# One register load for 25 blocks instead of one for each block, in the sums over the count matrix of a graph network

## The chip, the cores and the metric

The kernel runs on one NeuronCore of one Trainium2 chip. The metric is the device time of one execution in microseconds, the median of several runs. TensorE is the matrix engine (its LDWEIGHTS are listed as PEld), VectorE is DVE, ScalarE is ACT, GpSimd is POOL, and SyncE (SP) issues most of the DMA transfers.
## The reference

A graph with 12,500 nodes and 400,000 edges, sorted by destination, goes through an edge-conditioned network in two passes, and then through three layers of graph convolution:

```
def gcn_layer(h, W, b):
    h = h @ W
    msg = norm[:, None] * h[row]
    agg = segment_sum(msg, col, num_segments=N)
    return agg + b
h = relu(gcn_layer(x, W1, b1))      # 16 -> 64
h = relu(gcn_layer(h, W2, b2))      # 64 -> 64
out = gcn_layer(h, W3, b3)          # 64 -> 16
```

`row` and `col` are the sources and destinations of the edges, with a loop at each node. Layer norms with a residual stand after the first network and after the convolutions. The change concerns only the `segment_sum` of the three convolution layers.

## The kernel before

The edges are cut into 800 blocks of 500 (`NGB`). Since they are sorted by destination, the destinations of a block lie in a window of 20 nodes (`WA`) that starts at the block's first node; these first nodes are kept as 800 integers in one row of SBUF, `k["block_i"]`. Earlier stages have written a count matrix to DRAM: for each block, how many edges lead from each of the 12,500 sources to each of the 20 places of its window. The sources lie as 125 partitions by 100 columns (`NA`).

`block_sums` (line 1931) does a layer's sum with that matrix, and runs three times, for layers 0, 1 and 2. It goes over 32 chunks (`NCK`) of 25 blocks (`CG`); a chunk has 25 x 20 = 500 columns, one PSUM bank. `over_pairs` writes out the first two chunks with constants and puts the other 30 into a hardware loop with two chunks in a turn, so that addresses and semaphore values there are register expressions. Three engines take part:

- SyncE loads the counts of a chunk in four quarters (`QUARTERS`), one transfer each, into a ring of four buffers (line 1956). A quarter's buffer is asked for anew when TensorE has used it (`used`).
- TensorE multiplies the node terms with the counts (line 1977, weights of 64 columns at alternating halves of the array; in layer 1 also line 1972, weights of 128 columns), 25 columns of sources for each quarter, and adds all 100 up in one of two banks. Before a chunk it waits on `added` until VectorE has done with the bank's chunk, two chunks earlier.
- VectorE adds the bank's 25 pieces of 128 x 20 to `aggT` (node sums, 128 rows by node) at the window of each block (line 1993). For each block it reads the first node into a register with `value_load` (line 1988), which also bounds the value with an assertion, waits on `used` at the first block of a chunk (line 1990), and waits on `added` for the addition before it, since windows overlap (lines 1991 and 77).

Each engine works through its instructions in order. The stages before and after a layer (`first_norm`, `gcn_nodes`, `last_norm`) use `aggT` and are separated from it by a barrier at the end of the `Scope` (line 136).

The prediction also looks at another place, in `send_count_pass`, where SyncE reads five first nodes at once and takes them one by one, with one transfer for each (lines 889 to 894):

```
if t == 0:
    sp.load(firsts, k["tile_i"][0:1, bass.ds(g * T, T)])
first = sp.snap(firsts[t], min_val=0, max_val=N - WY)
```

and at SyncE's `value_load` of a single one in `send_again_pass` (line 1250).

Of the kernel before, what the change touches and what calls it, by code (L numbers as in the profile page):

```python
# [16 lines left out]
N = 12500  # L17
# [24 lines left out]
QA, TA, WA = 125, 4, 20  # L42
# [3 lines left out]
CG = 25  # L46
# [27 lines left out]
def at_least(eng, sem, value):  # L74

    if not isinstance(value, int) or value > 0:
        eng.wait_ge(sem, value)
# [1853 lines left out]
def block_sums(nc, d, k, layer):  # L1931

    agg = k["aggT"]
    rows = P
    with Scope(nc, f"dense{layer}") as c:
        ring = c.sb("ring", [P, QUARTERS, QW], I16)
        bank = c.banks()
        loaded = [c.sem(f"loaded{i}") for i in range(QUARTERS)]
        asked, turn, used, added = (c.sem(x) for x in ("asked", "turn", "used", "added"))

        def over_pairs(eng, step):
            for i in range(2):
                step(0, i)
            with eng.Fori(1, NCK // 2) as s:
                for i in range(2):
                    step(s, i)

        with nc.Block() as block:
            @block.sync
            def _(sp):  # L1950
                def step(s, i):
                    chunk = s * 2 + i
                    for q in range(QUARTERS):
                        at_least(sp, used, (chunk - 1) * QUARTERS + q + 1)
                        sp.sem_inc(asked, 1)
                        sp.dma_start(ring[:, q, :], d["counts"][:, q, bass.ds(chunk * (CG // SUB), CG // SUB), :].rearrange("p u n -> p (u n)")
                                     ).then_inc(loaded[q], 16)
                over_pairs(sp, step)

            @block.tensor  # L1960
            def _(pe):
                def step(s, i):
                    chunk = s * 2 + i
                    at_least(pe, added, (chunk - 1) * CG)
                    for q in range(QUARTERS):
                        pe.wait_ge(loaded[q], 16 * (chunk + 1))
                        pe.sem_inc(turn, 1)
                        counts = ring[:, q, :].bitcast(FP8).rearrange("p (u a n) -> p u a n", u=CG // SUB, n=SUB * WA)
                        nodes = range(q * (NA // QUARTERS), (q + 1) * (NA // QUARTERS))
                        if layer == 1:  # L1970
                            for a, node in enumerate(nodes):
                                nc.tensor.matmul(bank[i][:, 0:CW], k["terms"][:, node, 0:P], counts[0:NP, :, a, :], start=(node == 0), stop=False,  # L1972
                                                 skip_group_check=True)
                        for a, node in enumerate(nodes):
                            left = k["terms"][:, node, P:P + SIDE] if layer == 1 else k["terms"][:, node, 0:SIDE]
                            side = node % 2 * SIDE
                            mm = nc.tensor.matmul(bank[i][side:side + SIDE, 0:CW], left, counts[0:NP, :, a, :], start=(node < 2 and layer != 1),  # L1977
                                                  stop=(node >= NA - 2), skip_group_check=(layer == 1))
                        mm.then_inc(used, 1)
                over_pairs(pe, step)  # L1980

            @block.vector
            def _(v):
                def step(s, i):
                    chunk = s * 2 + i
                    for b in range(CG):
                        g = chunk * CG + b
                        base = v.value_load(k["block_i"][0:1, bass.ds(g, 1)], min_val=0, max_val=N - WA)
                        if b == 0:
                            v.wait_ge(used, (chunk + 1) * QUARTERS)  # L1990
                        at_least(v, added, g)
                        nodes = agg[0:rows, bass.ds(base, WA)]
                        nc.vector.tensor_tensor(nodes, nodes, bank[i][0:rows, b * WA:(b + 1) * WA], ALU.add).then_inc(added, 1)  # L1993
                over_pairs(v, step)

# [631 lines left out]
```

## Time and profile before

| | |
|---|---|
| median of 3 runs | 13050.34 us (13050.32 to 13052.34) |
| the profiled execution | 13049.63 us, of which the span 13047.7 us |
| busy share: TensorE / VectorE / ScalarE / GpSimd | 72% / 67% / 29% / 48% |
| HBM over the span | 111 GB/s |
| dense sums, layer 0 | 9992.2 to 10764.8 us of the span |
| dense sums, layer 1 | 10906.3 to 11989.1 us |
| dense sums, layer 2 | 12209.0 to 12973.4 us |

The shares are means over the whole span, of which the dense sums are the last fifth. Busy time counts only work of the engine itself. "Idle before" is the time for which an engine stood before an instruction, with what the profile takes for its end; "issue" means that nothing it shows was waited for. [...] Times in the rows count from the start of the span, in us.

### The profile page before, as it was taken

The page shows a single profiled execution, that of the slowest core. Times are in us where ns is not written, and L with a number is a line of the kernel's source. Part 1 is how long each engine was busy: PE and PEld are TensorE (multiplying, and loading weights), DVE is VectorE, ACT ScalarE, POOL GpSimd, SP SyncE. Part 2 cuts the span into 40 slices and gives each one's busy share as a digit, 9 for nine tenths or more (in the row PEclk, how much of TensorE's full clock was granted, in tenths as well). Part 3 has the DMA queues.
Part 4 walks back from the last instruction along what each step waited for, and adds up shares of the span by engine and source line. Part 5 has one row for each costly group of instructions (what it writes and reads, how often), then busy time and mean ns, then how long its engine had stood idle before and what let it go on. Part 6 is the DMA issues. An engine that isn't in the chain of part 4 may idle for free. (4 is left out here: it accounts for less than half of the span.)

```text
span 13047.7 us, 240819 instructions
## 1 busy us (share of the span) xinstructions
PE 9354.9 (72%) x53568; PEld 5308.0 (41%) x53568; DVE 8694.8 (67%) x20030; ACT 3754.5 (29%) x10332; POOL 6265.3 (48%) x6290
## 2 busy tenths in 40 slices
PE   0776676776677755588889999998834547998655
PEld 0444444444444444344444444444433224444423
DVE  5388888888888889899987676667686113111211
ACT  0355555555555530133332333233200000000000
POOL 0077777777777740377777777777700000000000
PEclk9988888888888876788875555555556778998776
DMA  3733333333333333222221111111134653553464
GB/s 127 192 95 97 96 97 93 97 97 96 97 97 97 93 108 111 67 75 75 77 62 44 43 44 44 43 44 43 40 131 182 265 235 131 194 196 118 184 271 180
DMA packets 1116005, 1460.04 MB, mean 112 GB/s; under 512 B 476529, under 2 KB 949850, under 8 KB 1061388
## 3 DMA queue, kind: packets, MB, share of 16 engines
q1 hardware_dynamic: 912710, 1365.28, 31.6%
q0 software_dynamic: 202624, 88.67, 3.1%
q14 instruction: 599, 4.91, 0.1%
q8 instruction: 72, 1.18, 0.0%
HBM read 1078.67 MB, written 374.33 MB: 111 GB/s over the span
## 5 line engine op out<-in xcount | busy, mean ns | idle before, releaser
L923 POOL DMA_INDIRECT table<-send_msg,send_idx x3125 | 3092.5, 990 | 1046.7 <-issue 900.5
L1288 POOL DMA_INDIRECT table<-send_msg,send_idx x3125 | 3065.0, 981 | 1051.7 <-issue 791.9
L961 PE MATMUL send_joined<-send_hot_k,send_hot_p 125*125 125x500 bf16 x5000 | 1423.0, 436 | 1185.7 <-ACT send_stage L1033 708.7
L1333 PE MATMUL send_joined<-fc_w,send_hT 49*128 49x320 f32 x6250 | 1977.9, 682 | 94.6 <-DVE send_prod L1489 93.3
L1993 DVE TENSOR_TENSOR aggT<-aggT,dense_bank 128x20 f32 x2400 | 422.7, 176 | 2202.1 <-DVE aggT L1993 1508.3
L1500 DVE TENSOR_REDUCE send_msg<-send_prod 128x32 f32<-128x640 f32 x1250 | 1225.6, 981 | 783.9 <-DMA table<-send_msg,send_idx 783.9
L1977 PE MATMUL dense_bank<-dense_ring,terms 125*64 125x500 fp8e4 x9600 | 1199.7, 409 | 648.0 <-DVE aggT L1993 618.7
L961 PEld LDWEIGHTS send_joined<-send_hot_k,send_hot_p 125*125 125x125 bf16 x5000 | 746.0, 158 | 1912.0 <-issue 1682.0
L1489 DVE TENSOR_TENSOR send_prod<-send_joined,send_xrow 128x640 f32<-128x640 f32 (+2 forms) x1430 | 1261.0, 882 | 125.9 <-issue 79.9
L1103 DVE TENSOR_SCALAR send_hot_k<-iota_k,send_keys 125x1000 bf16<-125x1000 f16 x2500 | 1271.1, 551 | 0.0
L1333 PEld LDWEIGHTS send_joined<-fc_w,send_hT 49*128 49x128 f32 x6250 | 1006.4, 285 | 631.0 <-issue 432.2
L1977 PEld LDWEIGHTS dense_bank<-dense_ring,terms 125*64 125x64 bf16 x9600 | 632.2, 119 | 1207.7 <-issue 868.4
L1373 ACT ACTIVATE send_hT<-send_bank,fc_b 128x384 f32<-128x384 f32 x625 | 363.2, 581 | 2405.9 <-PE send_bank L1303 2395.7
L1033 ACT ACTIVATE send_stage<-send_joined 125x1000 int16<-125x1000 f32 x625 | 633.1, 1013 | 1258.7 <-DMA counts<-send_stage 965.2
L1117 DVE TENSOR_TENSOR send_prod<-send_joined,send_hot_w 128x320 f32<-128x320 f32 x1250 | 656.7, 564 | 468.9 <-PE send_joined L948 468.9
L1303 PE MATMUL send_bank<-send_ea,fc_w 128*128 128x384 f32 x1250 | 884.1, 804 | 71.2 <-DMA send_win<-between_terms 67.6
L1008 ACT ACTIVATE send_off_key<-iota_b,key 128x100 f32<-128x100 f32 x3125 | 896.9, 365 | 23.9 <-POOL send_stage L914 23.9
L1702 PE MATMUL bucket_bank<-bucket_planes,bucket_hot 128*128 128x96 bf16 (+1 forms) x7000 | 414.6, 235 | 575.5 <-DVE bucket_planes L1687 570.7
L948 PE MATMUL send_joined<-send_prods,send_hT 49*128 49x160 f32 x6250 | 730.6, 336 | 0.0
L1972 PE MATMUL dense_bank<-dense_ring,terms 125*128 125x500 fp8e4 x3200 | 698.5, 375 | 9.0 <-DMA dense_ring<-counts 9.0
L1126 DVE TENSOR_REDUCE send_msg<-send_prod 128x40 f32<-128x320 f32 x1250 | 697.9, 558 | 0.0
L948 PEld LDWEIGHTS send_joined<-send_prods,send_hT 49*128 49x128 f32 x6250 | 573.1, 202 | 281.3 <-issue 280.0
(301 smaller groups left out, 11656.0 us busy)
## 6 DMA issues: line engine op xcount, KB each, us to landing
dense_ring<-counts SPq DMA_DIRECT2D x384, 1562.5 KB
counts<-send_stage SPq DMA_DIRECT2D x160, 1250.0 KB, 5.9
bucket_planes<-table SPq DMA_DIRECT2D x200, 560.0 KB
table<-send_msg,send_idx POOLq DMA_INDIRECT x6250
send_prods<-products SPq DMA_DIRECT2D x3125, 30.6 KB
send_ea<-in_ea_t SPq DMA_DIRECT2D x1250, 72.0 KB
send_ea<-in_ea_t SPq DMA_DIRECT2D x1250, 48.0 KB
products<-products_stage SPq DMA_DIRECT2D x50, 937.5 KB
```

The lines of the kernel that those rows point to most:

```text
L923: pool.indirect_dma_start(rows, bass.IndirectOffsetOnAxis(ap=idx[:, slot, t:t + 1], axis=0), msg[:, slot, t, at:msgw], None).then_inc(land ...
L948: nc.tensor.matmul(joined[:, (odd + j) % 2 * 2 + t % 2, t // 2 * wide:(t // 2 + 1) * wide], hT[own, slot, t // 2 * P:(t // 2 + 1) * P], pr ...
L961: mm = nc.tensor.matmul(block_ps[:, half, :], hot_p[:, half_slot, t, 0:QA], hot_k[:, half_slot, t, half * HALF:(half + 1) * HALF], start=( ...
L1008: ins = nc.scalar.activation(off_key[:, t, :], k["iota_b"][:, :], ACT.Abs, bias=k["key"][:, bass.ds(g * T + t, 1)])
L1103: return nc.vector.tensor_scalar(hot_k[:, (odd + j) % 2, t, :], k["iota_k"][:, :], keys[0:QA, odd, col:col + 1], keys[0:QA, odd, SUB * TA ...
L1288: pool.indirect_dma_start(rows, bass.IndirectOffsetOnAxis(ap=idx[:, slot, t:t + 1], axis=0), msg[:, slot, t, :], None).then_inc(landed[slo ...
L1303: nc.tensor.matmul(h_ps[:, 0:UP * P], w1[:, :], ea[:, slot, :], start=True, stop=True).then_inc(h_made, 1)
L1333: nc.tensor.matmul(joined[:, t % 4 if narrow(s, odd) else t, 0:nin * nout], hT[own, slot, t // 2 * P:(t // 2 + 1) * P], w2[own, :], start= ...
L1489: mm = nc.vector.tensor_tensor(prod[:, lot, :, :], joined[:, first:first + lot.stop - lot.start, 0:nin * nout].rearrange("p t (o i) -> p t ...
L1500: nc.vector.tensor_reduce(msg[:, slot, LOTS[n], :], prod[:, LOTS[n], :, :], AX.X, ALU.add).then_inc(sums, 1)
L1972: nc.tensor.matmul(bank[i][:, 0:CW], k["terms"][:, node, 0:P], counts[0:NP, :, a, :], start=(node == 0), stop=False, skip_group_check=True)
L1977: mm = nc.tensor.matmul(bank[i][side:side + SIDE, 0:CW], left, counts[0:NP, :, a, :], start=(node < 2 and layer != 1), stop=(node >= NA - ...
```

## The change

`firsts` is a list of 25 registers of VectorE, made once for each layer. At the head of a chunk one instruction loads the 25 first nodes of the chunk's blocks into them. For each block the value is then taken from its register with `snap`, with the same bounds; no load from SBUF stands there. The waits, the addition and its address are as before. TensorE's and SyncE's programs are unchanged.

```diff
                 def step(s, i):
                     chunk = s * 2 + i
+                    v.load(firsts, k["block_i"][0:1, bass.ds(chunk * CG, CG)])
                     for b in range(CG):
                         g = chunk * CG + b
-                        base = v.value_load(k["block_i"][0:1, bass.ds(g, 1)], min_val=0, max_val=N - WA)
+                        base = v.snap(firsts[b], min_val=0, max_val=N - WA)
                         if b == 0:
                             v.wait_ge(used, (chunk + 1) * QUARTERS)
                         at_least(v, added, g)
                         nodes = agg[0:rows, bass.ds(base, WA)]
                         nc.vector.tensor_tensor(nodes, nodes, bank[i][0:rows, b * WA:(b + 1) * WA], ALU.add).then_inc(added, 1)
+                firsts = [v.alloc_register(f"dense{layer}_first{b}") for b in range(CG)]
                 over_pairs(v, step)
```

## Rows read from the trace of the kernel before

**Rows 1.** Busy time by stretch: layers 0, 1 and 2.
```profile
core 0: us, PE busy (x) PEld busy (x) DVE busy (x) ACT busy (x) POOL busy (x), PEclk, DMA share, GB/s
9992.20:10764.80 772.60, 415.17 (x3200) 228.36 (x3200) 140.92 (x800) 0.00 (x0) 0.00 (x0) 0.75 0.65 266
10906.30:11987.00 1080.70, 1055.79 (x6400) 480.27 (x6400) 140.35 (x797) 0.00 (x0) 0.00 (x0) 0.99 0.51 190
12209.00:12973.00 764.00, 409.71 (x3200) 226.58 (x3200) 140.75 (x799) 0.00 (x0) 0.00 (x0) 0.77 0.66 269
```

**Rows 2.** Waits in layer 0: total us, times, longest us.
```profile
DVE aggT L1993 <- DVE aggT L1993: 497.4, 740, 1.0
...
PE dense_bank L1977 <- DVE aggT L1993: 311.4, 30, 13.5
...
PE dense_bank L1977 <- DMA dense_ring<-counts: 13.9, 6, 9.1
```

**Rows 3.** Timeline of layer 0, in the loop: start, duration.
```profile
10504.46 13.24 PE L1977 MATMUL dense_bank<-dense_ring,terms 125*64 125x500 fp8e4 x100 [13.42 <-DVE aggT L1993]
...
10506.72 0.18 DVE L1993 TENSOR_TENSOR aggT<-aggT,dense_bank 128x20 f32 x1 [0.67 <-DVE aggT L1993]
...
10522.38 0.18 DVE L1993 TENSOR_TENSOR aggT<-aggT,dense_bank 128x20 f32 x1 [1.02 <-issue]
...
10530.49 0.17 DVE L1993 TENSOR_TENSOR aggT<-aggT,dense_bank 128x20 f32 x1 [4.53 <-issue]
```

**Rows 4.** Lines 1988 and 1993 from 10055 to 10700: ns min/median/max.
```profile
L1988 DVEq FUSED_REGOPS  x1342: 64/190/190, 10055.0 to 10699.9; - x192
L1988 DVEq SEQ_ASSERT  x677: 23/23/23, 10055.6 to 10699.2; - x170
L1988 DVEq TENSOR_LOAD <-block_i x677: 298/300/333, 10055.8 to 10699.5; - x170
...
L1993 DVEq FUSED_REGOPS  x677: 46/46/46, 10055.6 to 10699.3; - x170
```

**Rows 5.** Timeline of VectorE in the first chunk of layer 0.
```profile
10015.58 0.18 DVE L1993 TENSOR_TENSOR aggT<-aggT,dense_bank 128x20 f32 x1 [0.58 <-DVE aggT L1993]
```

**Rows 6.** SyncE's queue, lines 889, 890 and 1250: ns min/median/max.
```profile
L889 SPq TENSOR_LOAD <-tile_i x625: 686/1237/2139, 620.7 to 4718.9; - x157
...
L890 SPq FUSED_REGOPS  x2980: 44/47/61, 622.1 to 4721.7; - x199
...
L1250 SPq TENSOR_LOAD <-base_i x625: 283/434/954, 5373.6 to 9417.7; - x157
```

**Rows 7.** The chain that ended last, linked operations in the last stage.
```profile
13029.97 0.02 issue
```

**Rows 8.** Timeline of TensorE at the head of layers 0 and 2.
```profile
10011.01 2.90 PE L1977 MATMUL dense_bank<-dense_ring,terms 125*64 125x500 fp8e4 x25 [1.46 <-DMA dense_ring<-counts]
...
10026.00 2.90 PE L1977 MATMUL dense_bank<-dense_ring,terms 125*64 125x500 fp8e4 x25 [0.85 <-DMA dense_ring<-counts]
...
12226.77 2.90 PE L1977 MATMUL dense_bank<-dense_ring,terms 125*64 125x500 fp8e4 x25 [0.88 <-DMA dense_ring<-counts]
...
12242.40 2.90 PE L1977 MATMUL dense_bank<-dense_ring,terms 125*64 125x500 fp8e4 x25 [0.87 <-DMA dense_ring<-counts]
```

**Rows 9.** Busy time by stretch, head of layer 0, columns as in the first group.
```profile
10010.00:10020.00 10.00, 7.29 (x65) 4.39 (x67) 1.41 (x8) 0.00 (x0) 0.00 (x0) 1.00 1.02 431
...
10026.00:10033.00 7.00, 2.98 (x27) 1.76 (x29) 1.58 (x9) 0.00 (x0) 0.00 (x0) 0.91 1.00 423
```

**Rows 10.** Timeline at the ends of layers 0, 1 and 2.
```profile
10764.57 0.18 DVE L1993 TENSOR_TENSOR aggT<-aggT,dense_bank 128x20 f32 x1 [0.67 <-DVE aggT L1993]
...
11968.44 0.17 DVE L1993 TENSOR_TENSOR aggT<-aggT,dense_bank 128x20 f32 x1 [12.24 <-PE dense_bank L1977]
...
11988.95 0.17 DVE L1993 TENSOR_TENSOR aggT<-aggT,dense_bank 128x20 f32 x1 [0.67 <-DVE aggT L1993]
...
12973.22 0.18 DVE L1993 TENSOR_TENSOR aggT<-aggT,dense_bank 128x20 f32 x1 [0.67 <-DVE aggT L1993]
```

## The prediction

> **What bounds the kernel now.** The change touches only the dense sums, so I first looked for their three stretches in the trace. The busy time by stretch [rows 1] gives 772.6 us for layer 0, 1080.7 for layer 1 and 764.0 for layer 2, and says what is not full: in layers 0 and 2 TensorE is busy 415 and 410 us, VectorE 141, the DMA engines 65%; in layer 1 TensorE is busy 1056 of 1081 us. So layer 1 is TensorE's. For layer 0 the waits [rows 2] name who holds it: TensorE waited 311.4 us for VectorE's additions (it may begin a chunk only when the additions of the chunk before the last one are done) and 13.9 us for the counts; VectorE waited 497.4 us for "itself". An engine that is 18% busy and waits for itself is held by its instruction stream.
>
> The timeline [rows 3] shows this: an addition takes 0.18 us after 0.67 us of nothing, so one in 0.85 us. About once in twenty there is a longer hole of 1.02 us (0.35 extra), and once in each turn of the loop (two chunks) one of 4.5 us (3.9 extra), which I take for the jump back. Check: 50 x 0.85 + 3.9 + 3 x 0.35 + 0.14 = 47.6 us for two chunks. TensorE works 13.24 us on the chunk there, after it had stood for 13.42 us.
>
> [...] I take 0.26 between 0.20 and 0.305: 6.5 us for a chunk instead of 21.3.
>
> **What it adds.** One load of 25 registers in a chunk. No such load is in the trace. The nearest rows are SP's [rows 6]: one register 283 ns at least, 434 in the median; five registers 686 and 1237. That is 101 ns for a further register by the least values and 201 by the medians, so 300 + 24 x 101 = 2.7 us, or 5.1 us. SP issues transfers between its loads and its times have two humps; VectorE issues none and its 677 loads lie between 298 and 333 ns, so I take the lower, 3 us. The bounds are 0.3 us (one price for an instruction) and 25 x 300 = 7.5 us (nothing saved by bundling); SP's longest, 2139/5, would make 10.7.
> [...]
>
> VectorE's queue then needs, for two chunks, 2 x (6.5 + 3) + 3.9 + 1.2 = about 24 us, if the hole at the jump stays (it may shrink with the shorter loop; I count nothing for that).
>
> **What is late next.** The counts. At the head of layer 0, when TensorE wasn't yet held by VectorE, each quarter of 25 matmuls waited for its transfer: groups of 2.90 us begin every 3.75 us [rows 8]; in layer 2 (15.63 us for four) every 3.91. The DMA engines were then at 100% and moved 423 to 431 GB/s [rows 9]; a quarter has 1.6 MB, which is 3.75 us. So the floor is 15.0 to 15.6 us for a chunk; I take 3.8 for a quarter, 15.2 for a chunk, 30.4 for two. VectorE's 24 lies under it. [...] Four transfers stand in the ring, so DMA is not starved by a late hand-back of one quarter.
>
> **The sum.** Layer 0: the fourth quarter starts at 10011.01; 124 more at 3.8 make 471.2; then 2.90 for the last quarter, 0.14 to the first addition, 24 x 0.26 + 0.18 = 6.4 for the last chunk: 10491.7 instead of 10764.75 [rows 10]. **273 us** less. Layer 2 in the same way from 12226.77: 12707.4 instead of 12973.40: **266 us** less. Layer 1: TensorE goes on without a stop and holds it, the load lies in VectorE's wait of 12 us; only the last chunk's additions stand free, 20.7 us from 11968.44 [rows 10], and become 6.4: **14 us** less. What follows each layer starts after its last addition, so all of it counts: 553 us. The profiled execution took 13049.63 us (span 13047.7, 1.9 around it), 0.7 below the median of 13050.34. 13050 - 553 = **12497 us**. With 3.75 for every quarter and 0.20 for an addition it is 281 + 274 + 16 = 571, so 12480.
>
> **Rivals.**
> 1. *VectorE stays the bound*, because a register of the load costs as much as a load. Two chunks reach 30.4 us when the load is 6.2 us, 247 ns for a register, and SP's median of 1237/5 is just that. Against it: SP's 686. At 7.5 us two chunks are 33.1: 16 x 2.7 x 2 layers = 86 more, 12583; with 0.305 for an addition 35.4 and 12657. At SP's longest, 10.7 us, 39.5: 12788. TensorE would still show waits for VectorE.
> 2. *The assertion stays* in the new form: 0.29 more for an addition, 0.55, two chunks 38.6 us, 12760. Against it: SP's rows of 47 ns.
> 3. *The transfers don't hold 426 GB/s* for 480 us; the rows show it for some 30 us at a time. If the rate sank by a sixth, to 355, a quarter would need 4.5 us and each layer 89 more than in my sum: 12675. For it: no row shows a long full stretch. Against: the rate didn't sag within [rows 9].
> [...]
> 4. *Slower than before.* The one mechanism: the load of 25 registers is at the head of the chunk, and in layers 0 and 2 nothing covers it if VectorE is late. It eats the whole gain from (47.6 - 5 - 13)/2 = 14.8 us on, 592 ns a register; at 20 us two chunks are 58 and the time is near 13380. No row has half of that (SP's longest is 428 ns a register).
>
> **Chances.** The forecast (counts bind layers 0 and 2) 0.72, 12480 to 12530; VectorE by the load 0.16; the assertion 0.03; the slower transfers 0.06; slower than before 0.03. The range 12470 to 12650 takes in the first, most of the second and leaves out about 0.15. A measurement of this kernel can tell 0.2% (26 us) from no change. Faster 0.96, same 0.01, slower 0.03.
>
> **What would show it.** One TENSOR_LOAD for a chunk, 96 in all, of 2.7 to 5 us; additions 0.20 to 0.31 us apart; TensorE's waits in layer 0 moved from VectorE to the counts; groups of 25 matmuls every 3.75 to 3.9 us through the whole layer; the DMA share near 1.0 and some 420 GB/s; layer 1 about 1066 us. It would be wrong if additions stand 0.5 us or more apart (something other than the load and assertion held the queue), if the load is over 6 us, or if quarters come more than 4 us apart with the DMA engines full.

## The result, and the profile after

| | before | after |
|---|---|---|
| median | 13050.91 us (4 runs) | 12491.83 us (4 runs, 12486.88 to 12495.14) |
| layer 0, first transfer issued to end of last addition | 772.6 us | 495.7 us |
| layer 1 | 1082.8 us | 1070.9 us |
| layer 2 | 764.0 us | 495.9 us |

The ratio is 0.9571, with a 95% interval of 0.9555 to 0.9588: 559 us less. The forecast was 12497. The three layers give 276.9 + 11.9 + 268.1 = 557 of the 563 us by which the two profiled spans differ (13047.7 and 12484.7); the other 6 lie in the stages outside, 3.8 of them before layer 0 begins.

Busy time by stretch, layers 0, 1 and 2 of the changed kernel; the columns are those of [rows 1]:

```profile
9988.36:10484.10 495.74, 372.74 (x3200) 215.66 (x3200) 140.83 (x800) 0.00 (x0) 0.00 (x0) 0.99 0.98 413
10624.88:11695.80 1070.92, 1056.93 (x6400) 480.52 (x6400) 140.85 (x800) 0.00 (x0) 0.00 (x0) 0.99 0.52 191
11914.80:12410.70 495.90, 373.48 (x3200) 216.04 (x3200) 140.80 (x800) 0.00 (x0) 0.00 (x0) 0.99 0.98 413
```

VectorE's busy time is the same as in [rows 1], 141 us: what went was never counted as busy. The DMA share of layers 0 and 2 rose from 0.65 to 0.98, and TensorE's granted clock (a share of its full one) from 0.75 to 0.99: from half of the time at 0.50 to nearly all of it at 1.00. TensorE's own busy time fell from 415 to 373 us. By the starts in the trace, 721 of layer 0's 3200 matmuls began at 0.50 in the kernel before and came 0.204 us apart in the mean, the others 0.104; in the changed kernel 18 began at 0.50.

The waits in layer 0, against [rows 2]:

```profile
DVE aggT L1994 <- PE dense_bank L1977: 252.0, 32, 23.5
...
PE dense_bank L1977 <- DMA dense_ring<-counts: 118.0, 127, 9.2
...
DVE aggT L1994 <- DVE aggT L1994: 3.4, 17, 0.4
```

TensorE no longer waits for VectorE at all (it was 311.4 us) but 127 times for a quarter of the counts; VectorE's waits for itself are gone (497.4 to 3.4). The additions do still wait for one another; what is left of that wait, some 0.13 us each time, is too short for this view to count.

The timeline of two chunks in the loop of layer 0, against [rows 3]:

```profile
10206.65 3.86 DVE L1994 TENSOR_TENSOR aggT<-aggT,dense_bank 128x20 f32 x13 [7.26 <-PE dense_bank L1977]
10207.34 2.90 PE L1977 MATMUL dense_bank<-dense_ring,terms 125*64 125x500 fp8e4 x25 [0.82 <-DMA dense_ring<-counts]
10210.66 3.56 DVE L1994 TENSOR_TENSOR aggT<-aggT,dense_bank 128x20 f32 x12 [0.15 <-DVE aggT L1994]
10211.11 2.90 PE L1977 MATMUL dense_bank<-dense_ring,terms 125*64 125x500 fp8e4 x25 [0.87 <-DMA dense_ring<-counts]
10214.85 2.90 PE L1977 MATMUL dense_bank<-dense_ring,terms 125*64 125x500 fp8e4 x25 [0.84 <-DMA dense_ring<-counts]
10218.59 2.90 PE L1977 MATMUL dense_bank<-dense_ring,terms 125*64 125x500 fp8e4 x25 [0.83 <-DMA dense_ring<-counts]
10221.63 7.72 DVE L1994 TENSOR_TENSOR aggT<-aggT,dense_bank 128x20 f32 x25 [7.41 <-PE dense_bank L1977]
...
10236.62 3.87 DVE L1994 TENSOR_TENSOR aggT<-aggT,dense_bank 128x20 f32 x13 [7.27 <-PE dense_bank L1977]
```

Quarters begin every 3.75 us, as at the head of the layer in [rows 8], and two chunks take 10236.62 - 10206.65 = 30.0 us instead of 47.6. The merged rows also give the additions' pace: the first of 13 additions begins 3.86 - 0.18 us before the last one, so (3.86 - 0.18)/12 = 0.307 us, and 0.31 over the whole layer. VectorE stands 7.3 to 7.4 us in each chunk; its queue fills 5.6 of them with the load:

```profile
L1986 DVEq TENSOR_LOAD <-block_i x96: 1846/5604/5643, 9987.9 to 12395.8; - x96
```

(min/median/max in ns). Two different durations stand in that row, and the single loads say which chunk has which:

```profile
L1986 DVEq TENSOR_LOAD <-block_i x1: 1872/1872/1872, 10063.8 to 10063.8; - x1
L1986 DVEq TENSOR_LOAD <-block_i x1: 5621/5621/5621, 10079.3 to 10079.3; - x1
L1986 DVEq TENSOR_LOAD <-block_i x1: 5611/5611/5611, 10094.6 to 10094.6; - x1
L1986 DVEq TENSOR_LOAD <-block_i x1: 5620/5620/5620, 10109.4 to 10109.4; - x1
```

Each fourth load took a third of the others' time. Chunk c begins at byte 100 c of the row, and the quick load at 10063.8 us is that of chunk 4. Taken by chunk over the three layers, the 24 loads of chunks 0, 4, 8 to 28 took 1846 to 1881 ns and the 72 others 5586 to 5643. The quick ones begin at a multiple of 16 bytes, counted from the row's start; chunks 2, 6, 10 and so on begin 8 bytes behind one and took 5592 to 5643. [Rows 6] have the same two humps: five registers are 20 bytes, so the loads of groups 0, 4, 8 and so on begin at a multiple of 16. Taken one by one in that trace, these 157 of SyncE's 625 loads have 693 ns in the median, and those of the three other kinds 1238 to 1247; so SyncE's minimum (686) and median (1237 ns) belong to two kinds of load, not to a quiet and a busy one.

### The profile page after: what moved, and what is told of

Same layout as the page of the kernel before. It is cut to its first block and busy times, and to the rows that moved or that the text cites. A ratio compares the mean times of both kernels' runs of the same rounds, so it can differ in the third digit from the quotient of the medians.

```text
span 12484.7 us, 233865 instructions
## 1 busy us (share of the span) xinstructions
PE 9233.6 (74%) x53568; PEld 5263.7 (42%) x53568; DVE 8691.6 (70%) x20030; ACT 3755.3 (30%) x10332; POOL 6270.9 (50%) x6290
## 3 DMA queue, kind: packets, MB, share of 16 engines
q8 instruction: 72, 1.18, 0.0%
## 5 line engine op out<-in xcount | busy, mean ns | idle before, releaser
L1977 PE MATMUL dense_bank<-dense_ring,terms 125*64 125x500 fp8e4 x9600 | 1121.0, 376 | 235.8 <-DMA dense_ring<-counts 235.8
```

## The experiments

Theory A below is that VectorE's queue is a sum of instruction times, that it was the bound of layers 0 and 2, and that the transfers are the bound now. "Before" ran beside each experiment on the same chip, between 13048.7 and 13057.8 us, and the ratios are against it; the times of single layers are from the profiled execution of each kernel.

**The parts of the change one by one.** First, a load for each block, but no assertion:

```diff
-                    v.load(firsts, k["block_i"][0:1, bass.ds(chunk * CG, CG)])
                     for b in range(CG):
                         g = chunk * CG + b
+                        v.load(firsts[b:b + 1], k["block_i"][0:1, bass.ds(g, 1)])
                         base = v.snap(firsts[b], min_val=0, max_val=N - WA)
```

> One part of the change alone: each block keeps a load of its own (25 loads of one register in a chunk), but the bounding assertion and its 190 ns of register arithmetic are gone. Theory A (VectorE's queue is a sum of instruction times): an addition is 64 + 300 + 46 ns and four instructions of 37 ns, 0.56 us, up to 0.65 if taking the value is an instruction of its own; two chunks 28 to 32.5 us and about 5 us of holes, so 33 to 37 us against the 30 us that the transfers need: VectorE still bound, 12590 to 12730 us. Theory B (only the loads' latency mattered, the assertion ran beside it): 13050 us.

Measured: 12605.4 us, ratio 0.9659 (0.9631 to 0.9687). The queue's rows of lines 1988 and 1989, and VectorE's timeline:

```profile
L1988 DVEq TENSOR_LOAD <-block_i x2400: 297/304/332, 9993.6 to 12524.9; - x185
L1988 DVEq FUSED_REGOPS  x2205: 64/64/71, 10046.3 to 12524.8; - x184
L1989 DVEq MOVE  x2310: 36/36/43, 9994.0 to 12525.3; - x193
```
```profile
10209.08 0.17 DVE L1994 TENSOR_TENSOR aggT<-aggT,dense_bank 128x20 f32 x1 [0.46 <-DVE aggT L1994]
10209.72 0.17 DVE L1994 TENSOR_TENSOR aggT<-aggT,dense_bank 128x20 f32 x1 [0.47 <-DVE aggT L1994]
```

64 + 304 + 36 + 46 and five instructions of 38 ns are 0.64 us, the pace of the timeline. The time is near the lower end of theory A's 12590 to 12730, because the 5 us of holes that I had counted for two chunks weren't there (more on this below). So the 25 loads alone, without the assertion, still leave VectorE the bound, by a little: layer 0 takes 545.6 us, 50 more than with the whole change.

Second, the one load for the chunk, but an assertion for each value:

```diff
-                        base = v.snap(firsts[b], min_val=0, max_val=N - WA)
+                        base = v.snap(firsts[b])
+                        base = nc.s_assert_within(base, 0, N - WA)
```

> The other part alone: one load of 25 registers in a chunk, but each value is bounded by an assertion again. Theory A: an addition is 0.30 + 0.19 + 0.02 + 2 x 0.037 = 0.58 us, a chunk 14.6 + 0.4 + 4.7 (load, mean of 5.6 three times and 1.9 once) = 19.7 us, two chunks 39.5 to 44 us with the holes: 12800 to 12950 us. Theory B (assertion runs beside): as the changed kernel, 12492 us.

Measured: 12716.3 us, ratio 0.9744 (0.9716 to 0.9772), so theory B falls, and the time is 84 us under theory A's range. I had counted 51 ns for taking the value and 190 for the bounds; they are one instruction here:

```profile
L1989 DVEq FUSED_REGOPS  x2400: 233/234/243, 9994.2 to 12642.2; - x185
L1990 DVEq SEQ_ASSERT  x2400: 23/23/39, 9994.5 to 12642.4; - x185
```
```profile
L77 DVEq ALU_OP  x5: 40/40/40, 10200.9 to 10203.0; - x5
```

234 + 23 + 40 (the value that the wait needs) + 46 for the address and five of 37 are 0.53 us, and that is the pace:

```profile
10211.81 0.17 DVE L1995 TENSOR_TENSOR aggT<-aggT,dense_bank 128x20 f32 x1 [0.35 <-DVE aggT L1995]
10212.34 0.17 DVE L1995 TENSOR_TENSOR aggT<-aggT,dense_bank 128x20 f32 x1 [0.36 <-DVE aggT L1995]
10218.67 0.17 DVE L1995 TENSOR_TENSOR aggT<-aggT,dense_bank 128x20 f32 x1 [6.16 <-PE dense_bank L1977]
```

The hole of 6.16 us at the chunk's head is the load of 5.6, now bare because VectorE is late. Layer 0 takes 607.8 us. Neither half of the change reaches the transfers' 496 us alone.

**The small term.** The change in layer 1 alone:

> The change in layer 1 alone; layers 0 and 2 as before. Theory A: TensorE bounds layer 1, so only the last chunk's additions are shorter, 20.7 us to 7.6: 13 us less than before, about 13038 us. Rival (the additions also held TensorE in layer 1): more than 30 us less.

Measured: 13046.8 us against 13057.8, ratio 0.9992 (0.9981 to 1.0004), which as a time tells nothing. In the trace, layer 1 takes 1069.7 us instead of 1082.8, 13.1 less, and the last chunk's additions 7.55 us instead of 20.7:

```profile
11966.72 7.55 DVE L1996 TENSOR_TENSOR aggT<-aggT,dense_bank 128x20 f32 x25 [25.22 <-PE dense_bank L1977]
```

**Alignment, and what is spare.** Rows of 28 places for each chunk, so that all of them begin at a multiple of 16 bytes:

```diff
+ROOM = 28
...
-nc.vector.tensor_copy(k["block_i"][:, :], first[:, :])
+nc.vector.tensor_copy(k["block_i"][:, :].rearrange("o (c n) -> o c n", n=ROOM)[:, :, 0:CG],
+                      first[:, :].rearrange("o (c n) -> o c n", n=CG))
...
-v.load(firsts, k["block_i"][0:1, bass.ds(chunk * CG, CG)])
+v.load(firsts, k["block_i"][0:1, bass.ds(chunk * ROOM, CG)])
...
-... "block_i": sb("block_i", [1, NGB], I32), ...
+... "block_i": sb("block_i", [1, NCK * ROOM], I32), ...
```

The changed kernel ran beside it:

> The changed kernel once more, to stand beside the next ones on the same chip: 12492 us, within 5.

> The first nodes lie in rows of 28 places for each chunk, so that the 25 registers of every chunk begin at a multiple of 16 bytes; nothing else is changed. Theory A (a load of registers is fast, 1.86 us, where its first byte is so aligned, and 5.6 us elsewhere, as each fourth chunk of the changed kernel hints): all 96 loads take 1.85 us; the time stays at 12492 us within 5, since the transfers bind and the load stood in a wait. Rival for the loads (the fast one in four has another cause, the position in the loop or what the queue did before): loads of 5.6 us remain. Rival for the time (the load held additions, and so TensorE): some 3.7 us less for each of 48 chunks of layers 0 and 2, 12310 us.

Measured: 12497.4 us for the changed kernel (ratio 0.9574, 0.9558 to 0.9590) and 12500.3 for the aligned one (0.9577, 0.9561 to 0.9593): the same. Both are 5 to 8 us above the 12492 expected, just outside the 5 us allowed. But all loads are now quick:

```profile
L1987 DVEq TENSOR_LOAD <-block_i x96: 1842/1857/1880, 9999.3 to 12409.6; - x96
```

So the place in the row, by itself, made the difference (nothing else was changed, and chunks now begin 112 bytes apart, each at a multiple of 16), and a load of 1.85 us instead of 5.60 left the time as it was while it lay in the wait. How near its edge it lies I meant to learn by issuing it twice, and first did that in a way that failed:

> The load of 25 registers is issued twice in each chunk. Theory A: in the changed kernel the load stands in VectorE's wait for the counts, with about 1.6 us to spare; twice it takes 11.2 us in three chunks of four and 3.7 in the fourth, so four chunks need 3 x 19.3 + 11.8 = 69.8 us against 60 us of transfers. VectorE becomes the bound in layers 0 and 2: 8 x 9.8 x 2 = 157 us more, about 12650 us. Rival (loads of the same row overlap or the load is hidden further): 12492 us.

> Aligned rows as in the run before it, and the load issued twice in each chunk. Theory A: 3.7 us of loads and 8.1 of the rest is under 15 us, so 12492 us within 5, where the unaligned load issued twice costs about 157 us. Rival (not the load's time but its place at the head of the chunk costs): about as slow as the unaligned double load.

Measured: 12497.2 us (0.9576, 0.9548 to 0.9604) and 12496.8 us (0.9574, 0.9558 to 0.9590). Neither says anything: both traces hold 96 loads, not 192. The second load into the same registers made the first one useless, and I take it that one was dropped when the program was built; the traces show only that it is missing. The next pair uses two sets of registers, both read:

```diff
+if layer == 1:
+    for part in range(0, CG, 5):
+        v.load(firsts[part:part + 5], k["block_i"][0:1, bass.ds(chunk * CG + part, 5)])
+else:
     v.load(firsts, k["block_i"][0:1, bass.ds(chunk * CG, CG)])
+if layer == 0:
+    v.load(again, k["block_i"][0:1, bass.ds(chunk * CG, CG)])
...
-base = v.snap(firsts[b], min_val=0, max_val=N - WA)
+base = v.snap((again if layer == 0 and b >= CG // 2 else firsts)[b], min_val=0, max_val=N - WA)
```

> Two things in one kernel, read by layer. Layer 0: two loads of 25 registers in a chunk into two sets of registers, of which the first half of the blocks uses the one and the second half the other, so that none of them can be dropped. Theory A: three chunks of four need 8.1 + 11.2 us of VectorE and the fourth 8.1 + 3.7, 69.8 us against 60 of transfers: layer 0 takes 8 x 9.8 = 78 us more than the changed kernel's 496, 574 us. Rival (the load is hidden further): 496 us. Layer 1: five loads of five registers instead of one of 25, in TensorE's shadow. Theory A (a load is quick where it begins at a multiple of 16 bytes): one load of five in four is quick as on SyncE's queue, the others take about 0.30 + 4 x 0.22 = 1.2 us; layer 1 takes as long as before this. In all about 12570 us.

> The same with rows of 28 places for each chunk. Theory A: the two loads of a chunk in layer 0 take 3.7 us, and 11.8 us of VectorE lie under 15 us: layer 0 stays at 496 us, where the kernel without aligned rows takes 574. Rival (not the load's time but a second one at the head of the chunk costs): about 574 too. In all 12492 us within 8.

Measured: 12571.7 us (ratio 0.9633, 0.9605 to 0.9661) without aligned rows, 12492.9 us (0.9573, 0.9545 to 0.9601) with them. Layer 0 takes 575.7 us (574 expected) and 496.1 us (496 expected). VectorE's timeline without alignment shows two bare loads, 11.5 us, and in one chunk of four 4.4:

```profile
10206.04 3.56 DVE L2000 TENSOR_TENSOR aggT<-aggT,dense_bank 128x20 f32 x12 [11.51 <-issue]
...
10218.01 7.74 DVE L2000 TENSOR_TENSOR aggT<-aggT,dense_bank 128x20 f32 x25 [4.39 <-issue]
10237.26 3.55 DVE L2000 TENSOR_TENSOR aggT<-aggT,dense_bank 128x20 f32 x12 [11.52 <-issue]
...
10256.74 7.72 DVE L2000 TENSOR_TENSOR aggT<-aggT,dense_bank 128x20 f32 x25 [11.90 <-issue]
```

This pair puts a price on the alignment where VectorE is late: 80 us in one layer. Its layer 1 gives the price of a load of five registers:

```profile
L1988 DVEq TENSOR_LOAD <-block_i x160: 592/1181/1209, 10703.9 to 11745.5; - x160
```

Each fourth of these loads, at bytes 0, 80, 160 and so on of the row, took 592 to 600 ns and the others 1179 to 1209. In layer 1 of the kernel with aligned rows the first and the last of a chunk's five loads, at 0 and 80 bytes from its start, took 589 to 600 ns, and the three between them, at 20, 40 and 60, 1180 to 1233.

**What binds now.** The loop's transfers made shorter, three fifths of each quarter; the rest of the buffer keeps the counts of an earlier chunk:

```diff
+subs = CG // SUB if isinstance(s, int) else 3
-sp.dma_start(ring[:, q, :], d["counts"][:, q, bass.ds(chunk * (CG // SUB), CG // SUB), :].rearrange("p u n -> p (u n)")
+sp.dma_start(ring[:, q, 0:subs * (QW * SUB // CG)], d["counts"][:, q, bass.ds(chunk * (CG // SUB), subs), :].rearrange("p u n -> p (u n)")
              ).then_inc(loaded[q], 16)
```

> The changed kernel with shorter transfers: in the loop each quarter loads three of its five fifths of the counts (2.25 us at the same rate instead of 3.75), so two fifths of the counts are those of an earlier chunk; all matmuls and additions are still done. Theory A (the transfers bind layers 0 and 2 now, VectorE is next with 12.8 us for a chunk in the mean, then TensorE with 11.6): four chunks take 51.2 us instead of 60, 2 x 7.5 x 8.8 = 132 us less, 12360 us. Rival (something else than the transfers makes the 15 us, TensorE's or VectorE's): 12492 us.

> The kernel before with the same shorter transfers (two fifths of the counts are those of an earlier chunk). Theory A (VectorE's queue bound it): no change, 13050 us within 10. Rival (transfers held it too): 50 us less or more.

> Aligned rows and the shorter transfers (two fifths of the counts are those of an earlier chunk). Theory A: VectorE needs 8.1 + 1.9 = 10 us for a chunk, transfers 9, TensorE 11.6 to 11.9, which binds: 30 x 3.25 x 2 = 195 us less than the changed kernel, 12297 us. Rival (VectorE binds with 12.8 us whatever the load takes): as the short transfers without alignment, 12360 us.

All three took some 492,000 us. I had forgotten that the kernel tests its sums after layer 0 and, where the test fails, does the rest in a general way; with wrong counts it fails. Their whole times mean nothing, but layer 0 was done as intended and can be read: 429.6 us for the changed kernel with short transfers (495.7 with whole ones; half of the expected 132 us for two layers is 66, and 66 it is), 758.7 for the kernel before (772.6), and 360.7 with aligned rows. In the last one TensorE has no gap in 280 us and bounds the layer:

```profile
10050.00:10330.00 280.00, 280.00 (x2660) 187.05 (x2657) 117.42 (x668) 0.00 (x0) 0.00 (x0) 1.00 0.99 364
```

2660 matmuls in 280 us are 10.5 us for a chunk; I had expected 11.75, four groups of 2.90 us and a little. The 2.90 is the length of a group that stands alone; here, back to back, a group took 2.63. So the layer lost 135 us, not the 98 expected. In the first, unaligned, VectorE binds where the load is slow:

```profile
10204.35 3.55 DVE L1995 TENSOR_TENSOR aggT<-aggT,dense_bank 128x20 f32 x12 [0.15 <-DVE aggT L1995]
10208.15 21.27 PE L1978 MATMUL dense_bank<-dense_ring,terms 125*64 125x500 fp8e4 x200 [2.71 <-DVE aggT L1995]
```

So the order is transfers (15.0 us a chunk), VectorE with unaligned loads (12.8 in the mean of four, by the sum and in the first kernel's timeline), TensorE (10.5). The kernel before lost 13.9 us with shorter transfers where I had said 10 at most for all layers. Its additions did not change; the 14 holes at the jump back did, from between 4.5 and 4.9 us to between 3.7 and 4.0, as here:

```profile
10142.76 0.18 DVE L1994 TENSOR_TENSOR aggT<-aggT,dense_bank 128x20 f32 x1 [3.75 <-issue]
```

Their sum is 13.5 us shorter. TensorE's waits for the counts were 14.7 us there and 13.9 before, so the transfers did not bind.

## Why the prediction was right

- *Layers 0 and 2 are held by VectorE's instruction queue.* Right, and shown by taking its parts away singly: the pace is 0.85 us in the kernel before, 0.64 without the assertion, 0.53 without the loads and 0.31 without both. The sum of the rows plus 37 ns for an instruction (an estimate from [rows 4]: 225 ns over six) gives the first three.
- *An addition takes 0.26 us (0.20 to 0.305).* Mis-sized: it took 0.31, just above the upper end. The last chunk is thus 7.6 us where I had 6.4. The rows of the changed kernel (51 + 46 ns and three instructions) give only 0.21 by the same sum, so the queue is no longer what sets the pace. The starts of the single instructions show what does: it is the wait on the addition before. That wait stands at the instruction which works out the address. An addition starts at 10062.059 us and takes 0.176; the address's instruction starts 0.038 after its end and takes 0.046, and the next addition starts another 0.047 later, 0.307 in all. Over the three layers the address's instruction starts 0.039 us after the end of the addition before it (median of 2397), and 0.14 after the last instruction of the queue; in the kernel before, and in the two kernels with one half of the change, it was the other way round, 0.05 after the queue's and 0.26 to 0.58 after the addition. I had taken 0.02 for this gap from a chain of larger operations, which have no address to work out behind the wait.
- *The load takes 3 us (0.3 to 7.5).* Mis-sized: 5.60 in three chunks of four, 1.85 in the fourth, 4.67 in the mean. I took SyncE's least value and called the median a disturbance; they were aligned and unaligned loads, and my chunk was mostly of the second kind. It had no effect on the time since it lies in a wait. The 5.1 us that SyncE's medians gave were nearer than my choice: 5604/25 = 224 ns for a register, where 3 us are 120. For an aligned row it is 1857/25 = 74.
- *The hole at the jump stays, 3.9 us.* It is gone. Equal waits of 7.3 and 7.4 us in both chunks of a turn don't show it, since a hole could hide in them; the kernels in which VectorE is late do. With two unaligned loads for a chunk (layer 0 of the mixed kernel, above) it stood 11.5 us before the second chunk of a turn and 11.9 before the first, behind the jump: 0.4 us for it. By the prediction's own sum with the measured additions and loads, 2 x (7.7 + 4.7) + 3.9 + 1.2 = 29.9 us, VectorE would have stood at the very edge of the transfers' 30.0, where I had 24. The time would hardly have been another even then, but that VectorE keeps clear of the transfers, at 12.8 us a chunk, was luck: the additions and the load were both mis-sized in the same direction, and the hole, for whose shrinking I had counted nothing, gave it back.
- *The counts bind next, at 3.8 us a quarter.* They do, at 3.75 (the rate at the head of the layer, held for 480 us), which gave back what the longer additions took: 277 and 268 us for layers 0 and 2 where I had 273 and 266. Rival 3 falls: the whole of layer 0, its start and end included, has 413 GB/s.
- *Layer 1 gives 14 us.* It gave 12 to 13.
- *Rival 1, the load.* Closer than it seemed: 5.6 us against the 6.2 from which VectorE would have been late by the prediction's sum (6.9 by what was measured: 15.0 less 8.1 for all but the load). Two such loads in a chunk cost 80 us in layer 0. *Rival 2, the assertion*, had 0.29 us for an addition; alone it costs 0.22. *Rival 4* would have needed a load of 14.8 us. Its argument was misread: "No row has half of that" is not so, since SyncE's longest, 428 ns a register, is over two thirds of the 592 needed (and over half of the 800 at 20 us).
- *TensorE's clock in the short gaps.* Its granted clock was 1.00 over 400 us of gaps of 0.8 to 0.9 us between quarters (the last row below), though the second of [rows 9] has 0.91. Without gaps a chunk took TensorE 10.5 us, so it was not the bound at 15.0.

## What to carry to other kernels

VectorE was busy for 141 of layer 0's 773 us and waited 497 for itself, and its instruction queue was what held it. Where a trace looks like this, list the queue's instructions of one step, add what stands between two of them (here about 37 ns, an estimate from [rows 4] that gave the paces of 0.85, 0.64 and 0.53 us), and compare with the pace before asking what the data work costs. Beside that sum stands a second one, the chain through a wait on the step before, with the instruction that carries the wait in it; here it set the pace, 0.307 us, once the queue's sum was 0.21. When such a step is shortened, look for the bound that is next at a place where the old one did not yet act (here the first two chunks of each layer, with a quarter every 3.75 us), since here it decided the gain; a load of 1.85 us for one of 5.60 gave nothing beyond it (12500.3 against 12497.4 us). Place registers that are loaded together so that they begin at a multiple of 16 bytes of the row: that made the load of 25 one of 1.85 us instead of 5.60, and with two such loads in a chunk, which made VectorE late, it was worth 80 us in one layer. And make sure that a doubled instruction is still there in the trace before its run is read: where the kernel asks for 192 loads, the traces of the first two such runs hold 96.

## What the runs showed of the hardware

- A load of registers into VectorE's queue from one row of SBUF took 0.30 us for one (before), 1.18 for five (the mixed kernel's layer 1) and 5.60 for 25 (the changed kernel) where it began off a multiple of 16 bytes of the row: 0.22 us for each further register. Where it began at one, it took 0.59 for five and 1.85 for 25 (the same kernels, and all 96 loads with aligned rows), 0.25 us for each further four.
- An addition of 128 x 20 that waits for the one before it, with an address from a register, came every 0.31 us at best in these kernels: 0.176 of work, 0.038 to the address's instruction, 0.046 for it, 0.047 to the next addition.
- The first instruction behind the loop's jump back on VectorE came 3.6 us late in the kernel before (layer 0), whose loop holds 306 instructions of VectorE in a turn, and 0.2 late in the kernel without the assertion, with 254. But in layer 1 of the kernel before, with the same 306, it came 0.2 late too; there VectorE waits 12 us and more for TensorE in each chunk. In this order, the jump and what follows it:

```profile
L1944 DVEq COMPARE_BRANCH  x1: 63/63/63, 10525.9 to 10525.9; - x1
L1944 DVEq FUSED_REGOPS  x1: 85/85/85, 10529.5 to 10529.5; - x1
...
L1944 DVEq COMPARE_BRANCH  x1: 56/56/56, 10210.5 to 10210.5; - x1
L1944 DVEq FUSED_REGOPS  x1: 92/92/92, 10210.7 to 10210.7; - x1
...
L1944 DVEq COMPARE_BRANCH  x1: 56/56/56, 11066.9 to 11066.9; - x1
L1944 DVEq FUSED_REGOPS  x1: 85/85/85, 11067.2 to 11067.2; - x1
```

  What VectorE does in the 3.6 us no row shows. The holes between additions at the jump were 3.7 to 4.0 us with shorter transfers (layer 0) against 4.5 to 4.9 in the kernel before, but layer 2 of the kernel before had 3.7 to 4.6 with whole ones, so what sets their length is open.
- In layer 0 of the changed kernel the 16 DMA engines, with a busy share of 1.01, moved 427 GB/s of counts into SBUF for 400 us on end:

```profile
10050.00:10450.00 400.00, 309.12 (x2667) 179.10 (x2663) 116.39 (x662) 0.00 (x0) 0.00 (x0) 1.00 1.01 427
```
